# Attention and routed experts on one core: three W2 loads, the bias load, the first gather and the one-hot operation are placed anew

### Which function is being tuned?

```python
x = x + layernorm(attention(layernorm(x)))        # Wc_down, Wq_up, Wkv_up, Wc_proj
f = layernorm(x)                                  # 4096 tokens of 256
assign = argmax(f @ centroids.T)                  # one of 8 experts
xn = layernorm(f) * ln_g[e] + ln_b[e]             # e = assign of the token
h = relu(xn @ W1[e] + b1[e])                      # W1: 8 x 256 x 1024
y = f + h @ W2[e] + b2[e]                         # W2: 8 x 1024 x 256
x = x + layernorm(y)
```

### What does the change do?

W2 of experts 0 and 1 is loaded in the last but one attention group, and that of expert 2 in the last one, each time once the exponentials of the group before are done; expert 3 is loaded where two loads stood, 4 and 5 between the stores, 6 at the end. GpSimd waits for the stores of x1_rows and for IDX and begins the first gather at the end of the first block, ahead of the barrier; SyncE no longer waits for the stores. The load of the output bias b2s waits until the first two gathers have landed (the semaphore first_x[1]). The one-hot operation writes its output in order of experts and reads its input strided, where it read in order and wrote strided.

```diff
@@ route_sync
                 if 4 < t < 7:
-                    load_w2(sp, W2s, w2_v, w2_in, t - 3)
+                    load_w2(sp, W2s, w2_v, w2_in, t - 5 + SOON)
...
-            for e in range(SOON, E - 1):
+            for e in range(SOON + 2, E - 1):
                 load_w2(sp, W2s, w2_v, w2_in, e)
-            for k in range(RX):
-                sp.wait_ge(x1_out[k], 16 * (NQD // RX))
@@ choose
-            dve.tensor_tensor(OH[:, :, 1:TE].rearrange("p e t -> p t e"), tie, over(best, [P, NT, E], 2),
+            dve.tensor_tensor(OH[:, :, 1:TE], tie.rearrange("p t e -> p e t"), over(best, [P, E, NT], 1),
                               ALU.is_equal).then_inc(oh_ready, 1)
@@ sort_vector
-            then(dve.scalar_tensor_tensor(out=IDX[:, :], in0=slp[:, NS:2 * NS], scalar=-float(P), in1=tok,
-                                          op0=ALU.mult, op1=ALU.add))
+            dve.scalar_tensor_tensor(out=IDX[:, :], in0=slp[:, NS:2 * NS], scalar=-float(P), in1=tok,
+                                     op0=ALU.mult, op1=ALU.add).then_inc(idx_ready, 1)
@@ attention, gpsimd
             normalise(NB - 1, 1)
+            for k in range(RX):
+                pool.wait_ge(x1_out[k], 16 * (NQD // RX))
+            pool.wait_ge(idx_ready, 1)
+            gather_first(pool, Y, x1_rows, IDX, first_x, 0)
@@ attention, sync
+                    if s == 4 and n >= NB - 2:
+                        sp.wait_ge(exp_done, NU * n)
+                        for e in ((0, 1), (2,))[n - NB + 2]:
+                            load_w2(sp, W2s, w2_v, w2_in, e)
...
             sp.wait_ge(st_ready, NU * NB)
-            for e in range(2):
-                load_w2(sp, W2s, w2_v, w2_in, e)
+            load_w2(sp, W2s, w2_v, w2_in, NG - 1)
@@ experts, sync
+            sp.wait_ge(first_x[1], 16)
             sp.dma_start(b2s[:, :], b2.rearrange("(u e) d -> u (e d)", u=1).broadcast_to([P, E * D])).then_inc(b2_in, 16)
@@ experts, gpsimd
-            for t in range(RING):
-                pool.indirect_dma_start(out=X1[:, t * D:(t + 1) * D], out_offset=None, in_=x1_rows[:, :],
-                                        in_offset=bass.IndirectOffsetOnAxis(ap=IDX[:, t:t + 1], axis=0),
-                                        bounds_check=NTOK - 1, oob_is_err=False).then_inc(first_x[t], 16)
+            for t in range(1, RING):
+                gather_first(pool, Y, x1_rows, IDX, first_x, t)
```

More of the change, by code:

```diff
@@ L211, in build @@
         eps2 = sb("eps2", [P, 1])
+        first_x = [sem(f"first_x{t}") for t in range(8)]
+        idx_ready = sem("idx_ready")
         attention(nc, eps, eps2, spare, xv, Wc_down, Wq_up, Wkv_up, Wc_proj, centroids, ident, identb, Y, W1s, w1_v, w1_in,
                   W2s, w2_v, w2_in, LT, LX, Wpx, xr_in, x1_rows, causal, thirds, lg, G, (ln_g, ln_b, b1),
-                  (below, ones, ints, intp), IDX, EX, PT)
-        experts(nc, spare, b2, ident, eps, eps2, Y, W1s, w1_in, W2s, w2_in, x1_rows, LT, IDX, EX, PT, out)
+                  (below, ones, ints, intp), IDX, EX, PT, first_x, idx_ready)
+        experts(nc, spare, b2, ident, eps, eps2, Y, W1s, w1_in, W2s, w2_in, x1_rows, LT, IDX, EX, PT, first_x, out)
 def load_w2(sp, W2s, w2_v, w2_in, e):
     sp.dma_start(W2s[:, e, :].rearrange("p (c d) -> p c d", c=FC), w2_v[e]).then_inc(w2_in, 16)
+def gather_first(pool, Y, x1_rows, IDX, first_x, t):
+    pool.indirect_dma_start(out=Y[:, t * D:(t + 1) * D], out_offset=None, in_=x1_rows[:, :],
+                            in_offset=bass.IndirectOffsetOnAxis(ap=IDX[:, t:t + 1], axis=0),
+                            bounds_check=NTOK - 1, oob_is_err=False).then_inc(first_x[t], 16)
 def rows_in(LT, k):
@@ L228, in attention @@
 def attention(nc, eps, eps2, spare, xv, Wc_down, Wq_up, Wkv_up, Wc_proj, centroids, ident, identb, Y, W1s, w1_v, w1_in,
-              W2s, w2_v, w2_in, LT, LX, Wpx, xr_in, x1_rows, causal, thirds, lg, G, params, masks, IDX, EX, PT):
+              W2s, w2_v, w2_in, LT, LX, Wpx, xr_in, x1_rows, causal, thirds, lg, G, params, masks, IDX, EX, PT, first_x,
+              idx_ready):
     below, ones, ints, intp = masks
@@ L1354, in _, with experts @@
             route_sync(sp, store_den, spread_den)
-def experts(nc, spare, b2, ident, eps, eps2, Y, W1s, w1_in, W2s, w2_in, x1_rows, LT, IDX, EX, PT, out):
+def experts(nc, spare, b2, ident, eps, eps2, Y, W1s, w1_in, W2s, w2_in, x1_rows, LT, IDX, EX, PT, first_x, out):
     with ExitStack() as ctx:
@@ L1386, in experts @@
         b2_in = sem("b2_in")
-        first_x = [sem(f"first_x{t}") for t in range(8)]
         zeroed = sem("zeroed")
```

### Where does the old version spend its time?

How to read it: one execution, slowest core, us unless ns; L and a number is a source line. 1 busy time by engine, 2 the same in 40 slices (tenths; PEclk the granted TensorE clock), 3 DMA queues, 4 the chain that set the end, 5 groups by cost and what they waited for, 6 DMA issues and landing times. The chain is left out here.

```text
span 891.6 us, 20230 instructions
## 1 busy us (share of the span) xinstructions
PE 827.0 (93%) x5520; PEld 495.9 (56%) x5521; DVE 638.7 (72%) x2133; ACT 551.0 (62%) x1244; POOL 287.8 (32%) x547
## 2 busy tenths in 40 slices
PE   6999999999999999999999999349999999999993
PEld 3533333333433334333333348349999999999993
DVE  7789889898888998888988607825555555555552
ACT  3624767766766777676776866035666666666661
POOL 4502322442244233432233322042433333344211
PEclk9977999999999999999999999669999999999998
DMA  6111233212311111101141019940011100110000
GB/s 201 45 37 61 82 102 110 70 65 85 105 59 49 40 56 54 58 31 56 63 151 39 26 42 299 338 162 19 29 33 34 35 29 26 35 31 20 20 22 1
DMA packets 55764, 62.92 MB, mean 71 GB/s; under 512 B 13166, under 2 KB 47366, under 8 KB 55568
## 3 DMA queue, kind: packets, MB, share of 16 engines
q1 hardware_dynamic: 51952, 53.71, 18.5%
q0 software_dynamic: 3744, 8.40, 3.0%
HBM read 36.12 MB, written 9.57 MB: 51 GB/s over the span
## 5 line engine op out<-in xcount | busy, mean ns | idle before, releaser
L1058 ACT ACTIVATE W2s<-bank 128x512 f32<-128x512 f32 (+1 forms) x512 | 257.1, 573 | 128.3 <-PE bank L970 126.0
L1108 DVE CUSTOM_DVE_ANT_0 room_kv<-bank,causal 128x384 bf16<-128x384 f32 (+3 forms) x512 | 220.8, 486 | 32.6 <-PE bank L939 31.5
L939 PE MATMUL bank<-room_kv,W2s 96*128 96x512 bf16 (+3 forms) x768 | 223.5, 337 | 7.7 <-DVE R L1080 5.1
L970 PE MATMUL bank<-W2s,room_kv 99*128 99x512 bf16 (+3 forms) x768 | 226.1, 332 | 4.6 <-ACT W1s L1058 2.7
L1111 DVE TENSOR_REDUCE MP<-bank 128x1 f32<-128x512 f32 x256 | 162.4, 681 | 13.6 <-PE bank L939 13.4
L1240 POOL TENSOR_SCALAR_AFFINE_SELECT W2s<-W2s 128x512 f32<-128x512 f32 x96 | 60.9, 635 | 297.2 <-ACT W2s L1058 295.0
L1507 PEld LDWEIGHTS hp<-XNT,LT 128*128 128x128 f32 x1248 | 147.8, 195 | 4.9 <-issue 1.8
L1507 PE MATMUL hp<-XNT,LT 128*128 128x128 f32 x1248 | 148.3, 278 | 2.4 <-issue 1.4
L970 PEld LDWEIGHTS bank<-W2s,room_kv 99*128 99x128 bf16 x768 | 68.3, 98 | 144.8 <-ACT W2s L1058 63.8
L1515 PE MATMUL yp<-W2s,LT 128*128 x624 | 141.2, 379 | 0.7 <-DVE z L1595 0.7
L987 PE MATMUL bank<-W2s,room_kv 128*32 128x512 f32 (+2 forms) x1152 | 128.6, 531 | 0.2 <-ACT W1s L1044 0.2
(11 more groups left out here) (185 smaller groups left out, 799.2 us busy)
## 6 DMA issues: line engine op xcount, KB each, us to landing
W2s<-W2s SPq DMA_DIRECT2D x160, 64.0 KB, 2.6
W1s<-in_L_ffn_W_dram SPq DMA_DIRECT2D x8, 1024.0 KB, 5.4
W2s<-in_L_ffn_W_dram SPq DMA_DIRECT2D x8, 1024.0 KB, 9.2
Y<-in_L_attn_x_dram SPq DMA_DIRECT2D x8, 512.0 KB, 6.5
Y<-W1s SPq DMA_DIRECT2D x32, 128.0 KB
W1s<-den_rows SPq DMA_DIRECT2D x16, 256.0 KB
LT<-in_L_attn_x_dram SPq DMA_DIRECT2D x8, 512.0 KB, 6.9
x_rows<-LT SPq DMA_DIRECT2D x8, 512.0 KB, 4.8
```

Of the source, the lines that this page charges most:

```text
L939: last = pe.matmul(bank[:, at:at + w], Q[0:NR, g, i // BW, h, i % BW * P:(i % BW + 1) * P], K[b % 2][0:NR, k * NQ:k * NQ + w], start=True, ...
L970: last = pe.matmul(dst[:, i, :], K[b % 2][0:KR, j * P:(j + 1) * P], Q[0:KR, g, c, h, off:NQ], start=True, stop=True)
L1058: act.activation(PR[t % RB][:, heads[0]:heads[-1] + 1, off:NQ], unit_of(ST[(NU * n + u) % STB], s), ACT.Exp, scale=SCALE).then_inc(exp_don ...
L1108: op = dve.tensor_tensor_reduce(junk[:, done % 2, at:at + w], src, causal[:, NQ - w:NQ], 1.0, LOWEST, ALU.add, ALU.max, dst)
```

### How fast was the old version?

| what | value |
|---|---|
| time, median of 3 runs | 896.11 us (895.42 to 897.19) |
| the profiled execution's own time | 893.3 us |
| its span in the trace | 891.6 us |
| TensorE (PE) busy | 827.0 us, 93% |
| VectorE (DVE) busy | 638.7 us, 72% |
| ScalarE (ACT) busy | 551.0 us, 62% |
| GpSimd (POOL) busy | 287.8 us, 32% |
| mean granted TensorE clock | 0.961 of full speed |
| moved by DMA | 62.92 MB, mean 71 GB/s |

### What did the forecast say?

The prediction took the chain from IDX through first gather, normalisation and transposes to the first expert matmuls as the bound; 3.9 us there and 0.4 us from the one-hot operation make 4.3 us less, giving 891.8 us, range 889.9 to 894.2.

### What happened to the run time?

The kernel needs nearly the same time, 0.44% less.

The changed kernel takes 892.0 us (median of 20 runs, 889.92 to 895.12) against 895.95 us for the kernel before on the same chip (20 runs, 893.35 to 899.43). The ratio is 0.9956, with a 95% interval of 0.9942 to 0.9969: some 4 us less, between 2.8 and 5.2.

A forecast was written before the change was run, and what follows sets the result against it.

The forecast's parts named there:

- The queue would be empty when IDX is written: Between attention and expert stage: with three to four megabytes (some 8 to 11 us of queue) moved, DMA is empty by IDX.
- ScalarE's weight copy would start 3.6 us after IDX: At the barrier before the expert stage: GpSimd arrives after some 0.7 us preparation and 1.29 us issue, delaying ScalarE's copy.
- The rest of that sum: From ScalarE's copy to the first expert matmul: copy 2.00 us, then 3.4 us; whole sum about 9.0 us after IDX.
- The early gather as a part of the gain: Ahead of the barrier: the first gather delays GpSimd only by its 1.29 us issue and some 0.7 us of preparation.
- The bias load: At the start of the expert stage: the 1 MB bias load moves behind the gathers, out of the DMA backlog.
- The one-hot operation would fall from 1.27 to 0.43 us and save 0.4 us: Before IDX: without strided writes the operation matches its neighbours' 0.43 us, and VectorE's queue gains about 0.4 us.
- The attention groups would not notice the moved loads: In the last attention groups: they stay as they are although three 1 MB loads move where DMA share is 0.10.
- The forecast's way to a slower time: Last two attention groups: moved loads delay small transfers TensorE awaits, 6 us per 2 MB; 897.8 us; chance of slower 0.05.
- the term for the seam: From IDX to the first expert matmul: about 9.0 us against 12.9, 3.9 us less.

### Why the time fell by 4 us, and where the prediction was off

The seam is the stretch from the end of the write of IDX, the table of rows that the gathers read, to the first expert matmul. The main cause of the gain is the emptied DMA queue in it. Before, the first gather of rows met engines busy with the loads of W2 and the bias, and took 7.00 us; with the change it takes 3.1 us, and the DMA share in 580 to 585 us is 0.09 in place of 1.09. With the W2 loads alone put back, the kernel took 897.02 us against 895.25 for the kernel before on that chip, so without these moves nothing of the gain is left. With the W2 loads and the one-hot operation moved, but the first gather and the bias load at their old places, the seam was 10.02 us against 12.94 before, and the time 893.86 us (0.9951 to 0.9990 of the kernel before). With loads, bias and one-hot moved and only the gather left behind the barrier it took 890.1 us, with a seam of 8.86 us; the whole change took 892.0 us in its own runs, with a seam of 10.57 us. The intervals of these two times overlap (0.9917 to 0.9956 and 0.9942 to 0.9969 of the kernel before), so it is the seam that shows what the early gather costs.

Point by point:

- *The queue would be empty when IDX is written.* Right to about a microsecond: the last W2 load, issued at 569.53 us, landed 10.9 us later, 1.2 us after IDX, and the first gather took 3.1 us. Before, beside the full queue, the first gather landed at 586.8 us, ahead of the last W2 load, which had been issued at 573.2 us and landed at 587.6 us. The Trainium skill says in "DMA: Bandwidth & Descriptors", section "Queues, rings and completion order", that each DMA engine takes turns, packet by packet, between the queues that have work for it. The traces agree in so far as a gather in its own queue was slowed by the other queue's backlog (6.1 to 7.0 us beside a full queue, 3.1 beside an empty one) and yet landed 0.8 us before the last W2 load; no run here shows single turns.
- *ScalarE's weight copy would start 3.6 us after IDX, as GpSimd comes to the barrier once the gather is issued, so the seam would shrink from 12.9 to 9.0 us.* This step failed. The copy started 5.28 us after IDX, and the seam was 10.57 us. The rest of that sum held: the copy took 2.00 us, and from the first root behind it to the first matmul it was 3.38 us, where 3.4 were forecast. The barrier was not passed before the gather had landed. In the three kernels with an early gather, the copy starts a nearly fixed time behind the landing: 583.33 to 584.49 us is 1.16 with a landing time of 3.1 us; 590.50 to 591.70 is 1.20 with 6.1 us; 587.82 to 588.99 is 1.17 with 6.3 us. The issue was 1.29 us in all three. In the two kernels with these loads moved and the gather behind the barrier, the copy starts 1.15 us behind the write of IDX. The Trainium skill says in "Perfetto Trace Analysis", section "DMA Instruction — SWDGE (GPSIMD)", that the profiled end of such an instruction is the last descriptor written, not the data moved. The rows agree, with 1.29 us against a landing after 3.1 us.
- *The early gather as a part of the gain.* The forecast counted it as harmless but for its issue. It costs: with the gather behind the barrier the seam was 8.86 us, as the copy of 2.00 us ran beside the gather. The early gather alone, on the kernel before, made the seam 14.88 us; the time, 895.96 against 895.25 us, shows no difference (0.9995 to 1.0029).
- *The bias load.* The forecast moved it behind the gathers and counted it as one more megabyte out of the queue. Right in kind: with it issued at once, and the gather behind the barrier, the gather took 4.25 us in place of 3.09, and the seam grew by the same 1.16 us.
- *The one-hot operation would fall from 1.27 to 0.43 us and save 0.4 us.* Nearly: it takes 0.61 us, and the stretch from its start to the end of IDX fell by 0.50 us.
- *The attention groups would not notice the moved loads.* Right: 77.35 us before, 77.38 after, over the stretch that holds all three. The forecast's way to a slower time, that the moved loads hold up small transfers of the last two groups, did not come about.

So 4.3 us were forecast as 3.9 from the seam and 0.4 from the one-hot. The profiles show 2.37 and 0.50, together 2.87 us; the term for the seam was too large by 1.5 us, as the early gather held the barrier until it landed. The time moved by 3.95 us, with an interval from 2.8 to 5.2 us. That the forecast of 891.8 us came so close to the measured 892.0 is luck as much as insight: in the two profiles no row shows the other 1.1 us, which lie within the spread of the runs. Why the barrier waits for the landing (what GpSimd does behind its last issue) no row shows, as GpSimd's lane is empty there.

### What carries over to other kernels?

Before a transfer is begun ahead of a barrier, look at what the barrier waits for: here an early gather held the engines until it landed, and cost more than it hid, as another engine had work to do beside it. Move bulk loads out of the stretch in which a small, dependent transfer sets the end, into one whose DMA share is low; three loads of 1 MB cost nothing where the share was 0.10. Try the parts of a combined change one by one: here one of them worked against the others.

### What was not expected of the hardware?

- The barrier between two blocks was not passed while a gather that GpSimd had issued ahead of it was under way: ScalarE's next instruction came 1.16 to 1.20 us behind the landing, whether that took 3.1, 6.1 or 6.3 us. A load issued by SyncE did not hold it: in the kernel before, ScalarE went on at 579.81 us, with a W2 load under way until 587.6 us.
- One 1 MB load issued 1.16 us ahead of a gather lengthened it by 1.16 us, to 4.25. That is less than the 2.9 us or so that 1 MB would take at the 364 GB/s seen in the full queue (an estimate).
- VectorE's operation of 128 x 256 elements took 1.27 us when it wrote bf16 strided, and 0.61 us when it wrote in order and read f32 strided.
